# Ten of 782 gathered tiles fetched row by row by the queues of SyncE and ScalarE

### What is the reference?

```python
def _L0_gnn_ref(x, edge_index, W1, b1, W2, b2):
    row, col = (edge_index[0], edge_index[1])
    x_col = x[col]
    feat = jnp.concatenate([x_col, x[row] - x_col], axis=-1)
    h = jax.nn.relu(feat @ W1 + b1)
    messages = h @ W2 + b2
    out = jax.ops.segment_max(messages, col, num_segments=x.shape[0])
    out = jnp.where(jnp.isneginf(out), jnp.zeros_like(out), out)
    return out
edge_index = jnp.stack([src, dst])
h = jnp.maximum(_layernorm(x, axis=-1), 0.0)
x = x + _L0_gnn_ref(h, edge_index, L0_gnn_W1, L0_gnn_b1, L0_gnn_W2, L0_gnn_b2)
```

### What does the change do?

One tile (the last of the four) of groups 50, 86, 122, 158 and 194 is fetched by SyncE, and one of groups 38, 74, 110, 146 and 182 by ScalarE. Each of its 128 rows has a register load of the source index and a DMA of one row of 512 bytes. A tile's rows are spread over 36 steps, 3 or 4 in each, ahead of the group that uses them. They go into two buffers per engine. In ScalarE's loop the evacuation now comes before the store of the window. The code of the wide branch is adapted too (left out here).

```diff
+    SIDE_N = 36
+    SIDE_SP = list(range(50, NG, SIDE_N))
+    SIDE_ACT = list(range(38, NG, SIDE_N))
+    ST_TILE = GT - 1
...
+        sp_rows = sb("sp_rows", [P, 2, F], f32)
+        act_rows = sb("act_rows", [P, 2, F], f32)
...
+        def tiles_pool(g):
+
+            return [t for t in tiles_in(g) if not (t == ST_TILE and (g in SIDE_SP or g in SIDE_ACT))]
+
         def tiles_gathered(g, slots=1):
 
-            return sum(len(tiles_in(k)) for k in range(g % slots, g + 1, slots) if k >= NRAW)
+            return sum(len(tiles_pool(k)) for k in range(g % slots, g + 1, slots) if k >= NRAW)
+
+        def side(g):
+
+            if g in SIDE_SP:
+                k = SIDE_SP.index(g)
+                return sp_rows[:, k % 2, :], S_[f"sp_side{k % 2}"], 16 * P * (k // 2 + 1)
+            if g in SIDE_ACT:
+                k = SIDE_ACT.index(g)
+                return act_rows[:, k % 2, :], S_[f"act_side{k % 2}"], 16 * P * (k // 2 + 1)
+            return None
+
+        def side_rows(eng, groups, start, i):
+
+            for k, g in enumerate(groups):
+                n = i - start(k)
+                if 0 <= n < SIDE_N:
+                    rows, signal, _ = side(g)
+                    if n == 0 and k >= 2:
+                        eng.wait_ge(S_["gi_done"], groups[k - 2] + 1)
+                    for p in range(P * n // SIDE_N, P * (n + 1) // SIDE_N):
+                        e = (g % GR) * GE + ST_TILE * P + p
+                        node = eng.value_load(src_row[g // GR:g // GR + 1, e:e + 1], min_val=0, max_val=N - 1)
+                        eng.dma_start(rows[p:p + 1, :], q_table[bass.ds(node, 1), :]).then_inc(signal, 16)
...
+            q_table_stored(sp)
             for g in range(AHEAD, NG):
                 load_row(g)
                 load_windows(g)
+                side_rows(sp, SIDE_SP, lambda k: AHEAD + k * SIDE_N, g)
...
             def gather(g, signal):
                 c = g % RING
                 wait(pool, "gi_done", g - RING + 1)
-                for t in tiles_in(g):
+                for t in tiles_pool(g):
...
+            q_table_stored(act)
             for s in range(NG + 2):
                 if s < NG:
                     hidden(s)
+                if 1 <= s <= NG:
+                    evacuate(s - 1)
                 if s >= 2:
                     store_window(s - 2)
-                if 1 <= s <= NG:
-                    evacuate(s - 1)
+                side_rows(act, SIDE_ACT, lambda k: k * SIDE_N, s)
...
+                if side(g):
+                    pe.wait_ge(side(g)[1], side(g)[2])
                 for t in tiles_in(g):
-                    i = pe.matmul(A_ps[g % 2][:, t * P:(t + 1) * P], G[:, g % RING, t, :], ident[:, :], start=False, stop=(t == GT - 1))
+                    rows = side(g)[0] if side(g) and t == ST_TILE else G[:, g % RING, t, :]
+                    i = pe.matmul(A_ps[g % 2][:, t * P:(t + 1) * P], rows, ident[:, :], start=False, stop=(t == GT - 1))
```

More of the change, by code:

```diff
@@ L99, in gnn_kernel @@
         src_row_f = sb("src_row_f", [R, RE], f32)
+        slow_index = sb("slow_index", [R, RE], i32)
         dst_x = sb("dst_x", [R, RE + 2], i32)
@@ L149, in gnn_kernel @@
             out_stored released
-            slow_v slow_store slow_idx slow_gather slow_scatter slow_zero slow_table slow_rows slow_raw raw_ready
+            slow_v slow_store slow_idx slow_gather slow_scatter slow_zero slow_table slow_rows slow_raw raw_ready slow_side
+            sp_side0 sp_side1 act_side0 act_side1
             """.split()}
@@ L331, in slow_setup @@
                 pool.wait_ge(S_["src_T"], 2)
-                d, a = src_row_f, src_row
+                d, a = src_row_f, slow_index
                 by_group = lambda t: t[:, :].rearrange("r (u e) -> r u e", u=GR)
@@ L364, in slow_gather @@
                 pool.wait_ge(S_["slow_idx"], 16 * (g + 1))
+                if side(g):
+                    rows, signal, value = side(g)
+                    pool.wait_ge(signal, value)
+                    pool.indirect_dma_start(rows, None, p_table[:, :],
+                                            bass.IndirectOffsetOnAxis(ap=idx_p[:, ST_TILE:ST_TILE + 1], axis=0),
+                                            compute_op=ALU.add).then_inc(S_["slow_side"], 16)
+                    pool.wait_ge(S_["slow_side"], 16 * sum(1 for k in range(g + 1) if side(k)))
                 signal = S_["slow_raw"] if g < NRAW else gathered[g % RING]
-                for t in tiles_in(g):
+                for t in tiles_pool(g):
                     pool.indirect_dma_start(G[:, g % RING, t, :], None, p_table[:, :],
```

### What did one profiled run look like?

One profiled execution on the slowest core, in us unless ns is written; L12 is line 12 of the kernel. 1 busy time (PEld: TensorE's weight loads), 2 busy tenths in 40 slices (PEclk: granted clock), 3 DMA queues, 4 the chain that ended last, 5 costly groups with the idle time before them and its releaser, 6 DMA issues.

```text
span 1022.5 us, 18102 instructions
## 1 busy us (share of the span) xinstructions
PE 840.8 (82%) x4860; PEld 554.4 (54%) x4860; DVE 524.5 (51%) x1278; ACT 312.8 (31%) x528; POOL 751.6 (74%) x791
## 2 busy tenths in 40 slices
PE   4674888888888888888888888888888878788886
PEld 3663555555555555555555555555555545455553
DVE  5874454555555554555555455455444545444453
ACT  4863222223222223222322222222222222222222
POOL 5557777777777777777777777777777777777773
PEclk9985899999999999999999999999999999999999
DMA  9568444444444444444444444445444444434331
GB/s 218 178 213 263 119 132 125 126 133 126 126 132 129 125 129 126 127 132 132 124 128 132 128 124 131 124 129 132 121 117 128 124 116 121 119 114 125 115 87 33
DMA packets 109177, 134.52 MB, mean 132 GB/s; under 512 B 50266, under 2 KB 67492, under 8 KB 108886
## 3 DMA queue, kind: packets, MB, share of 16 engines
q1 hardware_dynamic: 71642, 73.96, 26.0%
q0 software_dynamic: 25024, 51.30, 18.4%
q10 hardware_dynamic: 12408, 8.09, 2.7%
HBM read 120.63 MB, written 15.82 MB: 133 GB/s over the span
## 4 chain that ended last, share of the span: by engine, by line
PE 29%; POOL 19%; DMA 17%; ACT 14%; issue 12%; ACTq 5%; DVE 2%; SPq 0%; POOLq 0%; DVEq 0%
POOL G L305 19%; PE bank L613 14%; PE bank L633 13%; DMA out_dram<-res 12%; ACT ST L523 7%; ACT H L517 6%; ACTq L530 2%; ACTq L527 2%; DMA G<-q_table,idx_all 2%; DMA p_planes<-p_part 2%; DMA end_row<-in_dst_dram 1%; DMA x_sb<-in_x_dram 1%; PE bank L559 1%; PE bank L569 1%; DVE p_rest L751 0%
## 5 line engine op out<-in xcount | busy, mean ns | idle before, releaser
L305 POOL DMA_INDIRECT G<-q_table,idx_all x752 | 722.0, 960 | 241.8 <-issue 236.4
L781 DVE TENSOR_TENSOR_SCAN S<-rowbuf,S,bank 128x512 f32<-128x512 bf16 x195 | 249.6, 1280 | 436.1 <-PE bank L619 436.1
L633 PEld LDWEIGHTS bank<-ST,L 128*42 128x42 f32 x1568 | 160.8, 118 | 245.5 <-ACT ST L523 245.4
L517 ACT ACTIVATE H<-bank,b_col 128x512 f32<-128x512 f32 x196 | 134.8, 688 | 481.4 <-PE bank L613 478.6
L633 PE MATMUL bank<-ST,L 128*42 128x129 f32 x1568 | 212.3, 277 | 82.7 <-ACT ST L523 82.5
L613 PE MATMUL bank<-ident,G 128*128 128x128 f32 x1564 | 228.7, 290 | 26.1 <-DMA G<-q_table,idx_all 25.8
L619 PE MATMUL bank<-H,w_sb 128*128 128x512 f32 x392 | 222.8, 651 | 24.2 <-ACT H L517 0.7
L613 PEld LDWEIGHTS bank<-ident,G 128*128 128x128 f32 x1564 | 191.7, 193 | 67.1 <-DMA G<-q_table,idx_all 37.4
L523 ACT ACTIVATE ST<-bank 128x512 f32<-128x512 f32 x196 | 117.1, 597 | 187.2 <-DMA out_dram<-res 155.5
L625 PE MATMUL bank<-ident,S 128*128 128x128 f32 x784 | 119.0, 275 | 0.0
L619 PEld LDWEIGHTS bank<-H,w_sb 128*128 128x128 f32 x392 | 59.3, 190 | 99.8 <-ACT H L517 99.8
(11 more groups left out here) (72 smaller groups left out, 205.9 us busy)
## 6 DMA issues: line engine op xcount, KB each, us to landing
rowbuf<-rows_dram SPq DMA_DIRECT2D x196, 256.0 KB
G<-q_table,idx_all POOLq DMA_INDIRECT x752
p_win<-p_planes SPq DMA_DIRECT2D x196, 31.5 KB
out_dram<-res ACTq DMA_DIRECT2D x196, 21.0 KB
x_win<-in_x_dram SPq DMA_DIRECT2D x195, 21.0 KB
p_planes<-p_part SPq DMA_DIRECT2D x12, 336.0 KB
out_dram<-in_x_dram ACTq DMA_DIRECT2D x1, 3125.0 KB, 12.0
q_table<-q_rows SPq DMA_DIRECT2D x12, 224.0 KB
```

The costliest lines, as they stand in the source:

```text
L305: pool.indirect_dma_start(G[:, c, t, :], None, q_table[:, :], idx_of(g * GT + t)).then_inc(signal, 16)
L517: act.activation(H[:, g % 2, :], A_ps[g % 2][:, :], ACT.Relu, bias=b1_col[:, :]).then_inc(S_["h_done"], 1)
L633: i = pe.matmul(sel_ps[g % 2][0:WN, 0:F + 1], L[:, g % 2, t, :], ST[:, g % 2, t, :], start=(t == 0), stop=(t == GT - 1))
L781: dve.tensor_tensor_scan(S[:, k, :], rowbuf[:, g % AHEAD, 1, :], M_ps[k][:, :], initial, ALU.add, ALU.max).then_inc(S_["scan_done"], 1)
```

### How fast was the old version?

| | |
|---|---|
| time, median of 3 | 1024.59 us (1024.03 to 1025.94) |
| profiled execution, its time | 1024.31 us |
| span of its profile | 1022.5 us |
| PE busy | 840.8 us (82%) |
| POOL busy | 751.6 us (74%) |
| DVE busy | 524.5 us (51%) |
| ACT busy | 312.8 us (31%) |
| mean granted TensorE clock | 0.975 of full speed |

### What did the forecast say?

The prediction took the sequencers of SyncE and ScalarE, filled by the rows, as the bound: 110 us start, 180 steps of 6.1 us (1098 us), eight groups at 4.4 us, 10 us tail, about 1250 us; predicted 1245 us, range 1110 to 1310 us.

### What happened to the run time?

Slower: a run takes 37.1% more time than it did.

The changed kernel takes 1404.49 us (median of 4 runs, 1403.1 to 1405.5) against 1024.31 us: a ratio of 1.371, 95% interval 1.368 to 1.374. The prediction had the direction, and its range ended at 1310 us, 94 us too low.

A forecast was written before the change was run, and what follows sets the result against it.

The forecast's parts named there:

- the slack: SyncE's free time per step in the kernel before: 2.35 us of a 4.45 us cycle, beside 2.1 us of own work.
- GpSimd's saving of 12.5 us: Ten gathers fewer on GpSimd, which set the end before; worth 12.5 us, but predicted to be hidden by the longer steps.
- The price of a row, 1.15 us: Sequencer time for one row's register load and transfer on SyncE or ScalarE; 3.56 rows make 4.1 us per group.
- SyncE's own work: What SyncE issues per step besides the rows: 2.1 us (0.35, 1.3 and 0.4); with the rows its step becomes 6.2 us.
- its sum: The forecast's addition: 110 us start, 180 steps of 6.1 us (1098 us), eight groups at 4.4 us, tail of 10 us.
- The start: Time at the kernel's beginning until the groups start, put at 110 us.
- the stretch after the last row: The kernel's end after the 180 steps: eight groups at 4.4 us and a tail of 10 us.
- ScalarE's step at 5.8 us, with slack beside SyncE's,: ScalarE's sequencer per group: 0.9 us of load and 0.56 us of store issue before its rows, about 5.8 us in all.
- The serial sequencer: Claim that a sequencer handles loads and issues one after another, without overlap, so each row adds its full 1.15 us.
- The length of one register load,: Claim that a register load holds either sequencer for 0.45 to 0.46 us and the arithmetic after it for 0.15 us.
- That the store, moved behind the evacuation, helps only where GpSimd does not bind: In ScalarE's loop: the move takes a wait for the previous store off its path, useful only where GpSimd does not bind.

### Why the direction was right and the loss larger than predicted

The prediction named the right mechanism: a register load and a row transfer occupy the sequencer that issues them, 3.56 rows per step do not fit into the slack, the steps stretch, and GpSimd's saving of 12.5 us is hidden. It had the size of a row too small. **The main cause of the measured time is the register load and address of each of the 1280 rows, on the queues of SyncE and ScalarE**: with all row transfers kept but at constant addresses the kernel took 1021.45 us, with the loads 1404.49 us, and with one transfer for each of the ten tiles instead of rows 1020.82 us.

- *The price of a row, 1.15 us, is the step that failed.* It came from one register load and one issue that took SyncE 1.31 us in the kernel before, less an allowance for waits, and was used for both queues. Measured: 1.26 us on SyncE, 1.40 us on ScalarE. Of the 1.31 us the load was 0.46 and the issue 0.36 us; with the 0.50 and 0.26 us that they take in a row on SyncE it becomes 1.25 us, and with the 0.48 and 0.47 us on ScalarE 1.44 us. So there was next to nothing to take off for waits, and ScalarE's dearer issue was left out, though its store at a register address took 0.56 us in the kernel before. SyncE's own work was put at 2.1 us and is 7.33 - 4 x 1.26 = 2.3 us. So a step is 3.56 x 1.26 + 2.3 = 6.8 us; the prediction had 6.2, and its sum even used 6.1. Measured: 1235 us for 180 steps, 6.86 us each, where 1098 us were predicted, 137 us more. The start (117 us for 110) and the stretch after the last row (49 us for 45) add 11 us: 1253 + 148 = 1401 us, the span.
- *ScalarE's step at 5.8 us, with slack beside SyncE's,* was wrong by the same price: 3.56 x (1.40 - 1.15) = 0.9 us more makes it 6.7 us. Measured from its first row to its last: 1224 us for 180 steps, 6.80 us each. With rows on ScalarE alone the kernel took 1401.15 us, with rows on SyncE alone 1401.46 us (one run each). Each is a bound by itself, they are nearly equal, and the costs do not add.
- *The serial sequencer* was right. With rows on SyncE alone, its queue waited for the scan only 10.5 us in the whole kernel. The page "Perfetto Trace Analysis" ("DMA Instruction — HWDGE (DVE, Sync)") of the Trainium skill has the sequencer free for the next instruction only at the reported end of a DMA instruction. The trace agrees: load, arithmetic and issue of a row on SyncE add up to 0.50 + 0.15 + 0.26 = 0.92 us, less than the 1.26 us from one row to the next, so nothing overlaps.
- *The length of one register load,* put at 0.45 to 0.46 us with 0.15 us of arithmetic, was nearly right: 0.48 to 0.50 us (median) and 0.15 us. The page "DMA: Bandwidth & Descriptors" ("Latency and other measured facts") of the Trainium skill gives a load a floor of about 600 ns; here the instruction stays under it, so the measurement decides; with the arithmetic it comes to 0.63 to 0.66 us.
- *The halved TensorE clock was not foreseen.* After 3.7 us of idleness two matmuls took 2.08 us at a granted clock of 0.52, in place of 1.13 us at 1.00; the mean granted clock fell from 0.975 to 0.88. It is not the main cause: with rows on SyncE alone it was as low, 0.874, and cannot have held up the queue that set the pace by more than the 10.5 us that this queue waited. Where ScalarE's queue sets the pace, all waiting for TensorE added about 25 us by an estimate (0.3 us in each of the 80 steps with three rows); what of it is the clock's was not measured.
- *That the store, moved behind the evacuation, helps only where GpSimd does not bind* was too kind. It quickens the early groups, 1151 matmuls for 1022 in 200 us, yet alone it made the kernel 0.5% slower (1028.93 against 1024.32 us). Ten gathers fewer, each tile by one transfer, gave 1012.83 us in the old order and 1020.82 us in the new one. In the quicker stretch, from 150 to 350 us, 46 of 151 gathers take 1.2 us and not 0.94 us in the latter kernel, and with the order alone changed GpSimd, which sets the end, does 153 gathers for 159. That these gathers wait for an addition of VectorE is argued from when they start and end, not shown.

### What carries over to other kernels?

Before work moves to a queue that looks idle, cost it in sequencer time: from the start of one load to the start of the next, times the count per step, plus what the queue issues already; busy shares show none of it. Here one tile fetched by rows took 128 x 1.26 = 161 us of a sequencer to save 1.25 us of GpSimd. And a reordering that frees an engine which does not set the end can slow the one that does, so it is tested apart from the change it comes with.

### What did the runs show of the hardware that was not expected?

- The issue of one row took ScalarE's queue 0.47 us with a register address and 0.27 us with a constant one (medians of 640); SyncE's queue 0.26 and 0.25 us.
- Rows on either queue alone gave 1401 us (one run each), on both together 1404 us.
- A gather of GpSimd that began during a certain addition of 0.28 us on VectorE ended 1.35 us after the addition's start, whenever in it the gather began: 1.20 us long when begun 0.15 us into it, 1.10 us when begun 0.25 us into it, 0.94 us elsewhere. No gather that began outside it was above 1.1 us, between 150 and 950 us of two kernels.
